# Moving the sum of sixteen gathered rows from VectorE to TensorE in a two-block attention kernel

## The diff under test

- `sum_rows` and its semaphore go. TensorE sums the 16 scaled rows with 16 products by the identity that accumulate in psM, and ScalarE copies the values and the keys out of psM a beat later.
- Beats in psM are assigned anew: key turns at places of their own (`KT_AT`), other sums (`SUM_AT`) and turns (`TURN_AT`).
- The two norms' Newton rounds are done together on two columns, and NORM2 is moved by one beat so that they fall in one.
- The patches are laid out by the host in the order in which TensorE reads them, and one transfer loads a tile of them in place of three.
- A few semaphore increments of VectorE (`own`) go.

```diff
-KT, PROB, TURNED, RECIP, MIXED, SCALED = -1, 1, 2, 3, 4, 5
-TURN_AT = [STEPS * k - 4 for k in range(GROUP)]
+PROB, TURNED, RECIP, MIXED, SCALED = 1, 2, 3, 4, 5
+KT_AT = {0: 9, GROUP: 13, 1: 19, GROUP + 1: 22, 2: 26, GROUP + 2: 29, 3: 33, GROUP + 3: 37}
+TURN_AT = [-2, 6, 14, 20]
...
-SUM_AT = [7, 17, 24, 31]
-TOKENS, PROJ, Y1, NORM1, X1T, SIMS, QUERIES, BACK, STORE, Y2, NORM2 = -60, -57, -46, -44, -41, -38, 8, 44, 47, 48, 53
+SUM_AT = [3, 16, 23, 30]
+TOKENS, PROJ, Y1, NORM1, X1T, SIMS, QUERIES, BACK, STORE, Y2, NORM2 = -60, -57, -46, -44, -41, -38, 8, 44, 47, 48, 52
...
-                sp_.dma_start(view[0:C], src).then_inc(x_loaded, 16)
-                sp_.dma_start(view[C:P, 0:T - STRIDE], src[:, STRIDE:T]).then_inc(x_loaded, 16)
-                sp_.dma_start(view[C:P, T - STRIDE:T],
-                              src[:, T - 1:T].broadcast_to([C, STRIDE, VT])).then_inc(x_loaded, 16)
+                sp_.dma_start(xin[:], x[t:t + 1].rearrange("o p e -> (o p) e")).then_inc(x_loaded, 16)
...
                 if n >= 2:
-                    pool.wait_ge(kv_summed, n - 1)
+                    pool.wait_ge(m_full, M_USE["sum", (n - 2) // GROUP, (n - 2) % GROUP] + 1)
...
+                part = part_at(i, SUM_AT)
+                if part:
+                    t, h = part
+                    n = GROUP * t + h
+                    pe.wait_ge(scaled, n + 1)
+                    pe.wait_ge(m_read, M_USE["sum", t, h])
+                    for k in range(TOPK):
+                        last = pe.matmul(psM[:, 0:KV], ident[:], G[:, n % 2, k, :], start=(k == 0), stop=(k == TOPK - 1))
+                    last.then_inc(m_full, 1)
...
-                    xv = xin[:].rearrange("p (n s v) -> p s v n", s=STRIDE, v=VT)
+                    xv = xin[:].rearrange("p (s q) -> p s q", s=STRIDE)
...
+                part = part_at(i - 1, SUM_AT)
+                if part:
+                    t, h = part
+                    act.wait_ge(m_full, M_USE["sum", t, h] + 1)
+                    nc.scalar.copy(vs[:, t % TPB, h, :], psM[:, D:KV])
+                    nc.scalar.copy(kvn[0][:, 0:D], psM[:, 0:D]).then_inc(m_read, 1)
...
+            def newton():
+
+                v, half, y0, r = (nw[:, n, :] for n in range(4))
+                link(nc.vector.tensor_scalar(v, col[:, :, 7], EPS, None, ALU.add))
+                nc.vector.tensor_scalar(half, v, -0.5, None, ALU.mult)
                 link(nc.vector.tensor_scalar(y0.bitcast(U32), v.bitcast(U32), -0.5, float(0x5F3759DF), ALU.mult, ALU.add))
...
                 for _ in range(NEWTON):
-                    link(nc.vector.scalar_tensor_tensor(out=r, in0=v, scalar=y0, in1=y0, op0=ALU.mult, op1=ALU.mult))
-                    link(nc.vector.tensor_scalar(r, r, -0.5, 1.5, ALU.mult, ALU.add))
-                    link(nc.vector.tensor_scalar(y0, y0, r, None, ALU.mult))
+                    link(nc.vector.tensor_tensor(r, y0, y0, ALU.mult))
+                    link(nc.vector.tensor_tensor(r, r, half, ALU.mult))
+                    link(nc.vector.scalar_tensor_tensor(out=y0, in0=r, scalar=1.5, in1=y0, op0=ALU.add, op1=ALU.mult))
...
-            def sum_rows(t, h):
-                n = GROUP * t + h
-                dve.wait_ge(scaled, n + 1)
-                if n:
-                    dve.wait_ge(m_read, M_USE["kT", (n - 1) // GROUP, (n - 1) % GROUP] + 1)
-                rows = G[:, n % 2]
-                for half in (8, 4, 2):
-                    link(nc.vector.tensor_tensor(rows[:, 0:half], rows[:, 0:half], rows[:, half:2 * half], ALU.add))
-                nc.vector.tensor_tensor(kvn[0][:], rows[:, 0], rows[:, 1], ALU.add).then_inc(kv_summed, 1)
```

More of the change, by code:

```diff
@@ L65 @@
 ITEM = {SPAN * t + at: (t, h) for t in range(TILES) for h, at in SCORES_AT.items()}
+KEYS = {SPAN * t + at: (t, h) for t in range(TILES) for h, at in KT_AT.items()}
 NTH = {ITEM[at]: n for n, at in enumerate(sorted(ITEM))}
@@ L90, in uses @@
     for i in range(FIRST, LAST):
-        item = ITEM.get(i - KT)
-        if item and item[1] != OWN:
-            use(m, "kT", *item)
+        if i in KEYS:
+            use(m, "kT", *KEYS[i])
         if part_at(i, TURN_AT):
@@ L105, in uses @@
             use(m, "item", *ITEM[i - MIXED])
+        if part_at(i, SUM_AT):
+            use(m, "sum", *part_at(i, SUM_AT))
         for name, offset in (("queries", QUERIES), ("oT", BACK), ("wo", STORE), ("tokens", TOKENS), ("proj", PROJ)):
@@ L153, in build @@
         pT = sb("pT", [P, S])
-        col = sb("col", [P, 16])
+        col = sb("col", [P, 2, 8])
+        nw = sb("nw", [P, 4, 2])
         x1 = sb("x1", [P, 3, 2, D])
@@ L192, in build @@
         col2 = sb("col2", [P, 4, 4])
-        colb = sb("colb", [P, 16])
         y2 = sb("y2", [P, D])
@@ L230, in build @@
         scaled = sem("scaled")
-        kv_summed = sem("kv_summed")
         kv_evicted = sem("kv_evicted")
@@ L263, in load_x @@
             def load_x(t):
-                src = x[t:t + 1].rearrange("o c s v -> (o c) s v")
-                view = xin[:].rearrange("p (s v) -> p s v", v=VT)
-                sp_.dma_start(view[0:C], src).then_inc(x_loaded, 16)
-                sp_.dma_start(view[C:P, 0:T - STRIDE], src[:, STRIDE:T]).then_inc(x_loaded, 16)
-                sp_.dma_start(view[C:P, T - STRIDE:T],
-                              src[:, T - 1:T].broadcast_to([C, STRIDE, VT])).then_inc(x_loaded, 16)
+                sp_.dma_start(xin[:], x[t:t + 1].rearrange("o p e -> (o p) e")).then_inc(x_loaded, 16)
             sp_.sem_inc(y2_free, 1)
@@ L401, in _ @@
             for i in range(FIRST, LAST):
-                item = ITEM.get(i - KT)
-                if item and item[1] != OWN:
-                    t, h = item
+                if i in KEYS:
+                    t, h = KEYS[i]
                     pe.wait_ge(m_read, M_USE["kT", t, h])
                     if h < GROUP:
-                        pe.wait_ge(kv_summed, GROUP * t + h + 1)
+                        pe.wait_ge(m_read, M_USE["sum", t, h] + 1)
                         pe.transpose(psM[0:D, 0:P], kvn[0][:, 0:D], ident[:]).then_inc(m_full, 1)
@@ L483, in _ @@
                 if t is not None:
-                    pe.wait_ge(x_loaded, 48 * t + 48)
+                    pe.wait_ge(x_loaded, 16 * t + 16)
                     pe.wait_ge(m_read, M_USE["tokens", t])
-                    xv = xin[:].rearrange("p (n s v) -> p s v n", s=STRIDE, v=VT)
+                    xv = xin[:].rearrange("p (s q) -> p s q", s=STRIDE)
                     for s in range(STRIDE):
@@ L560, in _ @@
                     nc.scalar.copy(hn[:], psM[:, 320:384]).then_inc(m_read, 1)
-                item = ITEM.get(i - KT)
-                if item and item[1] != OWN:
-                    t, h = item
+                if i in KEYS:
+                    t, h = KEYS[i]
                     j, rows = t % TPB, slice(D * (h // GROUP), D * (h // GROUP) + D)
                     act.wait_ge(m_full, M_USE["kT", t, h] + 1)
-                    if h < GROUP:
-                        nc.scalar.copy(vs[:, j, h, :], kvn[0][:, D:KV])
-                    else:
+                    if h >= GROUP:
                         nc.scalar.copy(vs[:, j, h, :], kvn[1][:, 0:D])
@@ L631, in _ @@
             nc.vector.memset(hT[D:D + 1, :], 1.0).then_inc(ones_ready, 1)
+            nc.vector.memset(col[:], 1.0)
             link(nc.vector.memset(big[:], 0.0))
@@ L635, in width, with moments @@
                 return (t % TPB + 1) * P
-            def moments(c, y):
-                link(nc.vector.bn_stats(c[:, 4:10], y[:]))
+            def moments(which, y):
+                link(nc.vector.bn_stats(col[:, which, 0:6], y[:]))
                 own(dve)
-                link(nc.vector.bn_aggr(c[:, 10:12], c[:, 4:10]))
-                v, y0 = c[:, 13:14], c[:, 12:13]
-                link(nc.vector.tensor_scalar(v, c[:, 11:12], EPS, None, ALU.add))
+                link(nc.vector.bn_aggr(col[:, which, 6:8], col[:, which, 0:6]))
+            def newton():
+                v, half, y0, r = (nw[:, n, :] for n in range(4))
+                link(nc.vector.tensor_scalar(v, col[:, :, 7], EPS, None, ALU.add))
+                nc.vector.tensor_scalar(half, v, -0.5, None, ALU.mult)
                 link(nc.vector.tensor_scalar(y0.bitcast(U32), v.bitcast(U32), -0.5, float(0x5F3759DF), ALU.mult, ALU.add))
-            def newton(c):
-                v, y0, r = c[:, 13:14], c[:, 12:13], c[:, 14:15]
                 for _ in range(NEWTON):
-                    link(nc.vector.scalar_tensor_tensor(out=r, in0=v, scalar=y0, in1=y0, op0=ALU.mult, op1=ALU.mult))
-                    link(nc.vector.tensor_scalar(r, r, -0.5, 1.5, ALU.mult, ALU.add))
-                    link(nc.vector.tensor_scalar(y0, y0, r, None, ALU.mult))
+                    link(nc.vector.tensor_tensor(r, y0, y0, ALU.mult))
+                    link(nc.vector.tensor_tensor(r, r, half, ALU.mult))
+                    link(nc.vector.scalar_tensor_tensor(out=y0, in0=r, scalar=1.5, in1=y0, op0=ALU.add, op1=ALU.mult))
```

(18 more changed lines are left out.)

## What the kernel has to compute

```python
# x: (4, 64, 128, 64); 4 sequences of 1024 tokens of 64 values
h = tok_ref(x, W)                          # patches, rfft, projection
h = layernorm(h + attn_ref(h, ...))        # single head, causal
h = layernorm(h + ffn_ref(h, ...))
def ffn_ref(x, ...):
    q = (x @ Wq).reshape(b, n, 8, 64) * 64 ** -0.5
    kv_scores, indices = pk(x, Wq_pk, pk_keys)        # 16 of 4096 for each token and head
    k = einsum('bnhk,bnhkd->bnhd', kv_scores, keys_table[ind])
    v = einsum('bnhk,bnhkd->bnhd', kv_scores, values_table[ind])
    # causal softmax attention over q, k, v for each head, then
    return out @ Wo
```

## Where the time went without the edit

| | before |
|---|---|
| median of 3 runs | 3416.96 us |
| profiled execution, its span | 3419.72 us, 3417.8 us |
| TensorE products busy | 2850.8 us (83%) |
| VectorE busy | 2873.2 us (84%) |
| ScalarE busy | 2013.9 us (59%) |
| GpSimd busy (its gathers nearly all of it) | 2199.1 us (64%) |
| granted clock of TensorE, mean | 0.93 |
| the three Newton operations of a norm (VectorE) | 220, 154 and 214 ns, three rounds, two norms a tile |
| the token products from strided patches (TensorE) | 394 ns a record, 16 records a tile |

### One profiled run, no edit

The page is one execution under the profiler, slowest core; times in us unless marked ns, Lnnn a source line. Parts: engine busy times, 40 slices in busy tenths (PEclk is TensorE's granted clock), DMA queues, the critical chain, the costliest instruction groups (busy, mean ns, idle before and its releaser), DMA issues.

```text
span 3417.8 us, 61887 instructions
## 1 busy us (share of the span) xinstructions
PE 2850.8 (83%) x19792; PEld 2082.1 (61%) x19792; DVE 2873.2 (84%) x10403; ACT 2013.9 (59%) x4931; POOL 2199.1 (64%) x2053
## 2 busy tenths in 40 slices
PE   5477888888888888889987788888899788889998
PEld 4255666666665555666665556666666555566666
DVE  2888888989888888888889888898888888888863
ACT  1265556666665665566665556666566566556664
POOL 0476666766666776666766666676666776666672
PEclk9699889999999999999999989999999999899998
DMA  4111111111111111111111111111111211111110
GB/s 140 38 51 43 48 47 47 54 47 43 46 46 50 53 50 40 49 47 48 52 45 43 49 48 50 51 50 48 42 45 47 54 49 49 41 48 42 45 47 18
DMA packets 97381, 166.49 MB, mean 49 GB/s; under 512 B 58977, under 2 KB 59426, under 8 KB 96546
## 3 DMA queue, kind: packets, MB, share of 16 engines
q0 software_dynamic: 65536, 134.35, 13.8%
q1 hardware_dynamic: 31522, 28.19, 3.3%
HBM read 161.35 MB, written 1.05 MB: 48 GB/s over the span
## 4 chain that ended last, share of the span: by engine, by line
DVE 46%; PE 33%; issue 13%; ACT 7%; DVEq 0%; SPq 0%; DMA 0%; ACTq 0%
PE psW L384 9%; DVE G L666 7%; DVE ew L656 5%; PE psS L324 4%; DVE big L811 4%; PE psM L488 3%; PE psR L346 3%; DVE col L870 3%; DVE ri L691 3%; ACT G L523 3%; PE psM L335 3%; PE psR L352 2%; DVE ri L682 2%; DVE rs L687 2%; DVE rest L684 2%
## 5 line engine op out<-in xcount | busy, mean ns | idle before, releaser
L309 POOL DMA_INDIRECT G<-table,idx x2048 | 2195.4, 1072 | 1163.6 <-issue 676.6
L384 PE MATMUL psW<-tab,ew 128*128 128x128 f32 x8192 | 1176.6, 291 | 0.0
L384 PEld LDWEIGHTS psW<-tab,ew 128*128 128x128 f32 x8192 | 1064.1, 204 | 58.2 <-issue 51.1
L656 DVE SCALAR_TENSOR_TENSOR ew<-psR,ew 128x1024 f32<-128x1024 f32 x512 | 625.6, 1222 | 206.9 <-PE psR L353 169.8
L514 ACT ACTIVATE ew<-psR 128x1024 f32<-128x1024 f32 x512 | 524.2, 1024 | 399.9 <-PE psR L353 264.8
L523 ACT ACTIVATE G<-G,wgt 128x128 f32<-128x128 f32 x2048 | 651.4, 394 | 0.8
L346 PE MATMUL psR<-turned,sel 64*128 64x512 bf16 x1024 | 331.7, 406 | 98.7 <-DVE ew L656 97.1
L324 PE MATMUL psS<-kT,qT 64*128 64x512 f32 (+3 forms) x768 | 303.6, 503 | 42.3 <-ACT pT L595 34.9
L352 PE MATMUL psR<-turned,sel 64*128 64x512 bf16 x1024 | 333.6, 408 | 0.2
L353 PE MATMUL psR<-turned,sel 64*128 64x512 bf16 x1024 | 333.6, 408 | 0.0
L347 PE MATMUL psR<-turned,sel 64*128 64x512 bf16 x1024 | 332.7, 407 | 0.0
(11 more groups left out here) (133 smaller groups left out, 3785.0 us busy)
## 6 DMA issues: line engine op xcount, KB each, us to landing
G<-table,idx POOLq DMA_INDIRECT x2048
xin<-x SPq DMA_DIRECT2D x32, 256.0 KB
tab<-dense SPq DMA_DIRECT2D x4, 2048.0 KB, 11.2
xin<-x SPq DMA_DIRECT2D x32, 240.0 KB
out<-y SPq DMA_DIRECT2D x32, 32.0 KB
tab<-w_tok SPq DMA_DIRECT2D x4, 144.0 KB
xin<-x SPq DMA_DIRECT2D x32, 16.0 KB
iota<-iota_d SPq DMA_DIRECT2D x1, 256.0 KB
```

Of the source, the lines that this page charges most:

```text
L309: pool.indirect_dma_start(G[:, n % 2, k, :], None, table, bass.IndirectOffsetOnAxis(idx[:, t % 2, h, k:k + 1], 0),).then_inc(gathered[n % ...
L384: last = pe.matmul(psW[:, 0:KV], ew[beta // 2 % EW][:, beta % 2, q * P:(q + 1) * P], tab[k][:, c, :], start=(c == 0), stop=(c == CHUNKS - 1))
L656: nc.vector.scalar_tensor_tensor(out=weights, in0=psR[n % RING][:], scalar=15.5, in1=weights, op0=ALU.is_le, op1=ALU.mult).then_inc(w_read ...
```

## Forecast, written ahead of the run

TensorE was to become the bound: 90.4 + 15.5 - 1.5 = 104.4 us a turn, shrunk by a higher clock to 100, plus 5 of waits, 105; 1.8 us less over 32 turns, 57 us off, gives 3360 us, range 3265 to 3475.

## On the chip

New time over old: 1.0237, so slower.

The changed kernel took 3496.95 us, the median of four runs (3493.79 to 3502.02), against 3417.07 us (3411.77 to 3419.44). The ratio is 1.0237, with a 95% interval of 1.022 to 1.0255: slower by 80 us. The profiled execution took 3502.02 us, its span is 3500.2 us.

The account below looks back on a forecast made before the run.

Parts of the forecast that it names:

- Who is busy after the change: Engines over a tile's turn: VectorE falls from 93.4 to about 81 us, TensorE becomes the bound, ScalarE gains some 1.3 us.
- The price of the products: TensorE's 16 full-size f32 products for each gathered head's sum: 3.8 to 4.0 us a head, 15 to 16 us a turn.
- The tokens: TensorE's token records from contiguous patches: about 290 ns each against 394, giving back about 1.5 us a turn.
- The clock: TensorE's granted clock: 0.98 throughout if fuller, from 0.90 narrow and 0.97 wide; old work shrinks to about 86 us a turn.
- The gaps that fill: TensorE's idle time in a turn: 16 us before the change, 5 us of waits left after it.
- Narrow and wide turns: TensorE by attention width: narrow turns gain (busy 81.9 us, then about 96), wide ones lose (97, then about 110).
- The way to the other side: Clock doesn't rise, in-order TensorE keeps 8 us of waits: turn 112 us, 166 us more, 3583 us; slower overall given 0.34.

## Afterwards

### Why the prediction was wrong

It forecast 3360 us, 57 us faster, with a range of 3265 to 3475 us. The kernel took 3496.95 us.

**The main cause.** The sum of a gathered head's 16 rows costs TensorE 3.86 us and took VectorE 2.64 us, and it was moved from an engine that was busy 88% of the steady stretch to one that was busy 86%. Neither of the two had room. The changed kernel is 146 us slower than the same kernel with the sum put back on VectorE (3496.95 against 3351.06 us). With half as many rows gathered, so that no gather is late, the difference is 261 us (3424.31 against 3163.32 us). With a single product a head in place of 16, and the same half of the rows, the kernel took 3040.66 us: the 15 products cost 384 us, and the adds on VectorE 123 us. The other parts of the change, the joint norms, the contiguous patches and the new beats, are together a gain: with the sum alone back on VectorE the kernel took 3351.06 us, 64 us less than the kernel before. How these 64 us fall to the three was not tried.

**Who is busy after the change: right.** The forecast was that VectorE would fall from 93.4 to about 81 us of a turn of 106.5 us and that TensorE would become the bound. VectorE fell from 88% to 73% of the steady stretch, TensorE rose from 86% to 93%, and VectorE's waits for TensorE's key products rose from 169.8 to 714.4 us. ScalarE was to gain some 1.3 us a turn by a further copy and gained nothing that shows (2013.9 and 2013.5 us in all).

**The price of the products: right.** The forecast was 3.8 to 4.0 us a head, from eight such products that took 2.00 us in the trace before. Measured: 3.86 us a head, 493.9 us in all. The tokens were to give 1.5 us a turn and gave 1.6 (117.0 to 65.0 us over 32 turns).

**The clock: right.** The forecast was that a fuller TensorE would be granted 0.98 throughout, in place of 0.90 in narrow turns and 0.97 in wide ones, and that its old work would shrink by about 4.4 us a turn. In windows of 400 us of the steady stretch the clock went from 0.93 to 0.95 up to 0.97 to 0.99, so nearly all of the time at the upper of its two levels, 2.4 GHz. Products that the change doesn't touch lost 134 us, 4.2 us a turn. With the sum alone back on VectorE the granted clock was 0.924, and the largest group of them (psW) took 1174.6 us, as in the kernel before (1176.6 us) and not as in the changed one (1139.5 us). The Trainium skill, "TensorE: Matmul & The Clock Gate", section "What's actually happening", has the clock gated by how busy the engine has been lately; the trace agrees in direction, with 0.930 for the whole execution at 83% busy and 0.966 at 90%.

**The gaps that fill: the step that failed.** The forecast took 16 us of TensorE's idle time in a turn and left 5, so 11 us a turn were to pay for the products, and no row showed that these gaps would fill. The runs showed 7.2 us. The turn is worked out anew here, from one tile's query eviction to the next: it takes 101.8 us before the change, not 106.5 (the forecast took a stretch of 8.4 turns for eight). Of 101.8 us TensorE worked 86.8 and stood 15.0. After the change the turn is 104.2 us, of which it works 96.4 and stands 7.8. The busy part grew by 9.6 us, just what the forecast's own terms give (15.5 - 1.5 - 4.4 = 9.6). So the turn grew by 2.4 us where it was to shrink by 1.8, and over 32 turns these 4.2 us (134 us) are nearly all of the 137 us between forecast and result. Of the 4.2 us, 2.8 are idle time that stayed above the 5 us, 1.1 are idle time that was never there, and 0.3 are a slip in the forecast's arithmetic: its turns of 106.5 and 105 us differ by 1.5 us, and the 1.8 it reported come from the whole time over 32. A sum in which 9.6 us of new work stand against 11 us of hoped-for gaps decides its sign by a term that no row gave.

**What held the gaps open.** In part a new wait: the first head's rows are scaled four beats earlier, and their gather is not there. In the trace ScalarE stands up to 7.34 us at that place, and TensorE up to 6.36 us behind it; over the execution ScalarE waited 85.7 us for gathered rows, and hardly at all before. With half of the rows gathered the kernel took 3424.31 us, 73 us less, and TensorE stood 6.1 us of a turn. This wait is not the main cause: without it the kernel is no faster than the kernel before (3415.14 us beside it), which had its whole gather. The rest was never open to the new products. In that kernel TensorE is busy 92% of the span, and what idle time is left consists of short waits, mostly for ScalarE's work on what lies in PSUM (the longest in total 46.3 us for its exponentials of the scores). There, taking away eight of the 16 products saved 218 us where TensorE's busy time fell by 222 us, and the next seven 166 us for 203 us: next to none of the first eight was hidden in gaps. Which of the short waits could be had by another order of the beats was not tried.

**Narrow and wide turns: half right.** The forecast was that turns with narrow attention would gain and wide ones lose. The widest went from 107.8 to 115.4 us, with TensorE busy 110.3 us of it (forecast 110). The narrowest was to fall and rose from 94.8 to 97.4 us, for it is there that the beat is short and the gather late; with half of the rows gathered it took 91.0 us.

**The way to the other side.** The forecast's strongest contrary case was a clock that doesn't rise and 8 us of waits a turn, 3583 us. TensorE's idle time came out so (7.8 us a turn) and the clock didn't: the slower outcome needed only one of the two.

### What to carry to other kernels

When two engines are each near 87% busy, moving work from one to the other pays only if it is cheaper on the receiver: price it there against the whole of the gap that can really be filled, and don't count on it without a row that shows it; here about half of the idle time was filled (7.2 of 15.0 us), where over two thirds were counted on. Work out the period from two like events of neighbouring tiles, not from the whole time over their number. When everything is put on fixed beats, a stage of fixed length (here a gather of 16 transfers) must be checked against its beats at the shortest beat, and again after each gain that shortens it.

### What the runs showed that was not expected

- The gather was a second bound hidden close under the first. With the sum on VectorE, halving it took 188 us off (3351.06 to 3163.32 us), and with the sum on TensorE 73 us (3496.95 to 3424.31 us): the slower the compute, the less the same gather costs. In a kernel near two limits, the price of one part read on one background is not its price on another: 146 and 261 us for the same move.
- GpSimd's issue of a gather's rows has a steady length and some long ones, and the long ones go with a VectorE operation. The changed kernel shows, where VectorE compares 4096 codes of 16 bits for 2.27 us,

```profile
1223.26 1.05 POOL L306 DMA_INDIRECT G<-table,idx  x1 [0.30 <-issue]
...
1224.41 2.27 DVE L809 TENSOR_TENSOR big<-code,iota 128x4096 uint16<-128x4096 uint16 x1
...
1224.62 2.87 POOL L306 DMA_INDIRECT G<-table,idx  x1 [0.30 <-issue]
1227.80 0.94 POOL L306 DMA_INDIRECT G<-table,idx  x1 [0.30 <-issue]
```

  The median of the 2048 issues is 0.94 us, and 143 took over 1.8 us. Each of the 143 overlaps a VectorE operation of two 16-bit operands on `big`. This comparison runs 64 times, and each time one issue ends 0.81 to 0.83 us after it does. An issue thus waits for that operation's end, wherever it began under it; no run without the operation was tried.
- The same 512 token records of TensorE took 394 ns on average from strided patches and 282 ns from contiguous ones. That isn't the clock: with the sum back on VectorE it was granted 0.924, and the contiguous records took 282 ns too.
